# An attention convolution over y scratch rows: 136 places a row, smaller group constants, and a last tile of two output rows

## The diff under test

A row of the scratch goes from 130 to 136 float16 places a half, so that one channel's row is 544 bytes instead of 520. The borders that GpSimd clears are one place on the left and seven on the right. Room is made in SBUF: two 128x256 group constants become one 128x2x32 selector, the statistics are summed per group by matmuls with 32 columns, and VectorE picks the two channels' values of each partition with a multiply and a reduce; `r0up` has 32 columns and is spread to channels in four operations instead of two; `eye16` has 192 columns instead of 384; `ystage` has no half-empty buffers for the v block. In the last of the 22 tiles, taps, splits and transposes cover two output rows instead of six.

```diff
-WP = W + 2
+WP = W + 8
...
-        eye16 = sb("eye16", [P, 2, C], f16)
+        eye16 = sb("eye16", [P, C], f16)
...
-        ystage = view(12480, P, [NB, LOAD_ROWS, 2, WP], f16)
-        y2v = [view(22880 + s * GV * 2 * WP * 2, P, [GV, 2, WP], f16) for s in range(2)]
+        ystage = view(13056, P, [NQ * LOAD_ROWS + LOAD_ROWS + HALF, 2, WP], f16)
+        y2v = [view(22848 + s * GV * 2 * WP * 2, P, [GV, 2, WP], f16) for s in range(2)]
...
-        grp_a = sb("grp_a", [P, 2 * P])
-        grp_b = sb("grp_b", [P, 2 * P])
+        gsel = sb("gsel", [P, 2, GROUPS])
+        picked = sb("picked", [P, 2, GROUPS])
...
+        def rows_made(it, s):
+
+            return H - (TILES - 1) * TOUT if isinstance(it, int) and it == ITERS - 1 and s else TOUT
...
-            clear_borders(0, NB)
+            clear_borders(ystage, ((0, 1), (1 + W, WP)))
...
-                k = b * TILES + it * 2 + s
+                k, nr = b * TILES + it * 2 + s, rows_made(it, s)
...
-                    nc.scalar.activation(tile_out(q, 0), tile_in(s, q), ACT.Copy).then_inc(qk_hi, 1)
+                    nc.scalar.activation(tile_out(q, 0, nr), tile_in(s, q, nr), ACT.Copy).then_inc(qk_hi, 1)
...
-            def taps(bank, tile, g_in, g_band):
+            def taps(bank, tile, g_in, g_band, nr):
...
-                            last = nc.tensor.matmul(bank[:, i * BAND:(i + 1) * BAND], tile[:, g_in + i, y_low, dx:dx + W],
-                                                    bands[:, w_low, g_band + i, dx, :], start=n == 0, stop=n == 8,
+                            last = nc.tensor.matmul(bank[:, i * BAND:i * BAND + nr * TC], tile[:, g_in + i, y_low, dx:dx + W],
+                                                    bands[:, w_low, g_band + i, dx, 0:nr * TC], start=n == 0, stop=n == 8,
                                                     skip_group_check=True)
...
                 for s in range(2):
-                    for i, g in enumerate((grp_a, grp_b)):
-                        nc.tensor.matmul(misc[1][:, s * C:(s + 1) * C], colb[:, i, s, :], g[:, 0:C],
-                                         start=i == 0, stop=i == 1, skip_group_check=True)
-                for m in range(2):
-                    for i, g in enumerate((grp_a, grp_b)):
-                        last = nc.tensor.matmul(misc[1][:, 2 * C + 2 * m:2 * C + 2 * m + 2], g[:, m * P:(m + 1) * P],
-                                                col[:, i, :], start=i == 0, stop=i == 1, skip_group_check=True)
+                    for i in range(2):
+                        last = nc.tensor.matmul(misc[1][:, s * GROUPS:(s + 1) * GROUPS], colb[:, i, s, :], gsel[:, i, :],
+                                                start=i == 0, stop=i == 1, skip_group_check=True)
...
-                    transpose_pair(b, it, s, rp)
+                    if rp < rows_made(it, s) // 2:
+                        transpose_pair(b, it, s, rp)
...
                         v_tile(b, it, s, b + 1, units[0:2])
-                        transpose_pair(b, it, s, 2)
                         output_pair(b, it, s, 0)
...
-                link(nc.vector.scalar_tensor_tensor(nbias[:, :], st_m[:, GROUPS:], -1.0, st_v[:, GROUPS:], ALU.mult, ALU.mult))
...
+                for t, per_channel in ((st_v, st_scale), (st_m, ch_mean)):
+                    link(nc.vector.tensor_tensor(picked[:, :, :], gsel[:, :, :], groups(t), ALU.mult))
+                    link(nc.vector.tensor_reduce(per_channel[:, :], picked[:, :, :], AX.X, ALU.add))
+                link(nc.vector.scalar_tensor_tensor(nbias[:, :], ch_mean[:, :], -1.0, st_scale[:, :], ALU.mult, ALU.mult))
+                link(nc.vector.tensor_scalar(r0up[:, :], st_v[:, :], UP, None, ALU.mult))
...
-                    link(nc.vector.tensor_tensor(mt[:, 2 * g:2 * g + 2, :],
-                                                 acc[2 + g][0:HC, 0:2 * C].rearrange("p (h c) -> p h c", h=2),
-                                                 r0up[0:HC, :].rearrange("p (a c) -> p a c", a=1).to_broadcast([HC, 2, C]),
-                                                 ALU.mult))
+                    for i in range(2):
+                        link(nc.vector.tensor_tensor(mt[:, 2 * g + i, :].rearrange("p (n c) -> p n c", c=GC),
+                                                     acc[2 + g][0:HC, i * C:(i + 1) * C].rearrange("p (n c) -> p n c", c=GC),
+                                                     r0up[0:HC, :].rearrange("p (n a) -> p n a", a=1)
+                                                     .to_broadcast([HC, GROUPS, GC]), ALU.mult))
```

More of the change, by code:

```diff
@@ L60, in conv_kernel @@
 def conv_kernel(nc, x, w_qk, w_dw, masks_in, select_in, w_proj_t, temperature, wide_w, wide_t, bias,
-                group_a, group_b, ident_in, res_eye_in, out):
+                group_sel, ident_in, res_eye_in, out):
     f32, f16 = mybir.dt.float32, mybir.dt.float16
@@ L112, in conv_kernel @@
         zeros = sb("zeros", [P, P], f16)
-        space = sb("space", [P, 8840])
+        space = sb("space", [P, 8976])
         def view(at, parts, shape, dt=f32):
@@ L125, in view @@
             return v.rearrange(f"p ({names}) -> p {names}", **{f"d{i}": k for i, k in enumerate(shape)})
-        y2 = [view(at, P, [TG, 2, WP], f16) for at in (22880, 0)]
+        y2 = [view(at, P, [TG, 2, WP], f16) for at in (22848, 0)]
         gs = view(0, HQK, [HEADS, 2 * HQK])
@@ L144, in select @@
             return (select_a[:, i, :], select_b[:, i, :], select_c[:, i, :], (select_e, select_d)[i])[h]
-        colbs = [view(at, P, [2, 2, P]) for at in (0, 16640)]
+        colbs = [view(at, P, [2, 2, P]) for at in (0, 17408)]
         z_out = view(0, P, [CGROUPS, TOUT, 2, CG], f16)
@@ L170, in conv_kernel @@
         col = sb("col", [P, 2, 2])
-        st_m = sb("st_m", [P, GROUPS + 2])
-        st_v = sb("st_v", [P, GROUPS + 2])
-        st_t = sb("st_t", [P, GROUPS + 2])
+        st_m = sb("st_m", [P, GROUPS])
+        st_v = sb("st_v", [P, GROUPS])
+        st_t = sb("st_t", [P, GROUPS])
         nbias = sb("nbias", [P, 2])
         st_scale = sb("st_scale", [P, 2])
-        r0up = sb("r0up", [P, C])
+        ch_mean = sb("ch_mean", [P, 2])
+        r0up = sb("r0up", [P, GROUPS])
         small = sb("small", [HC, HEADS])
@@ L262, in q_unit @@
         def q_unit(n, t, bank):
-            return n, t, bank, t, y_stored[t], n
+            return n, t, bank, ystage[:, t * LOAD_ROWS:(t + 1) * LOAD_ROWS], y_stored[t], n
         def v_unit(n, t, bank, odd, pairs):
-            return n, t, bank, t - NQ if odd else t, yv_stored[t - NQ][odd], pairs
+            row = LOAD_ROWS * ((t - NQ) if odd else t)
+            nr = LOAD_ROWS if BOTH[t] == 16 else HALF
+            return n, t, bank, ystage[:, row:row + nr], yv_stored[t - NQ][odd], pairs
         def q_slot(it, i, late):
@@ L302, in halves, with tile_in, tile_out, value_in @@
                 body((j, 1))
[L304 to L314, removed]
+        def rows_made(it, s):
+            return H - (TILES - 1) * TOUT if isinstance(it, int) and it == ITERS - 1 and s else TOUT
+        def tile_in(s, q, nr):
+            return acc[(s * BANKS_T + q) % 3][:, 0:GPB * BAND].rearrange("p (g r c) -> p r c g", r=TOUT, c=TC)[:, 0:nr]
+        def tile_out(q, low, nr):
+            return qk[:, 0:nr, low, :].rearrange("p r (c g) -> p r c g", g=TG)[:, :, :, q * GPB:(q + 1) * GPB]
+        def value_in(s, q, nr):
+            return acc[(s * BANKS_V + q) % 2][:, 0:GPB * BAND].rearrange("p (g r c) -> p r c g", r=TOUT, c=TC)[:, 0:nr]
+        def value_out(q, low, nr):
             if q * GPB < GVA:
-                v = vrow[:, :, low * CA:(low + 1) * CA].rearrange("p r (c g) -> p r c g", g=GVA)
+                v = vrow[:, 0:nr, low * CA:(low + 1) * CA].rearrange("p r (c g) -> p r c g", g=GVA)
                 return v[:, :, :, q * GPB:(q + 1) * GPB]
-            v = vrow[:, :, 2 * CA + low * CB:2 * CA + (low + 1) * CB]
+            v = vrow[:, 0:nr, 2 * CA + low * CB:2 * CA + (low + 1) * CB]
             return v.rearrange("p r (c g) -> p r c g", g=GV - GVA)
@@ L335, in conv_kernel @@
         PRODUCTS = [(0, 0, 0), (0, 1, 0), (1, 0, 0), (2, 0, 1), (2, 1, 1)]
-        N_CONST = 14
+        N_CONST = 13
         BELOW = Y_ROWS - H - 1
@@ L346, in _ @@
             for dst, src in (
-                (grp_a[:, :], group_a), (grp_b[:, :], group_b), (ident[:, :], ident_in),
+                (gsel[:, :, :], group_sel), (ident[:, :], ident_in),
                 (eye_tmp, res_eye_in),
@@ L414, in store_y @@
             def store_y(b, slot):
-                for n, t, _, buf, stored, _ in slot:
+                for n, t, _, slab, stored, _ in slot:
                     c0, c1 = BLOCKS[t]
@@ L424, in store_y @@
                     if c1 - c0 == P:
-                        sp.dma_start(dst, ystage[:, buf, :, :, :].rearrange("p r s w -> p r (s w)")).then_inc(stored, 16)
+                        sp.dma_start(dst, slab.rearrange("p r s w -> p r (s w)")).then_inc(stored, 16)
                     else:
```

(65 more changed lines are left out.)

14 lines of the change are left out of this document (7 added, 7 removed).

## What the kernel has to compute

```python
# x: (8, 192, 128, 128) float32
def L0(x, w_qkv, w_dw, temperature, w_proj):          # heads = 4, hc = 48
    qkv = einsum('bchw,oc->bohw', x, w_qkv)            # 192 -> 576 channels
    qkv = depthwise_conv_3x3(qkv, w_dw, padding='SAME')
    q, k, v = split(qkv, 3, axis=1)                    # each (b, 4, 48, 128*128)
    q, k = l2norm(q), l2norm(k)                        # over the pixels
    attn = softmax(einsum('bhcn,bhdn->bhcd', q, k) * temperature)
    return einsum('bchw,oc->bohw', (attn @ v).reshape(b, c, h, w), w_proj)

# _gn: group norm, 32 groups of 6 channels
x = x + L0(_gn(x), ...)
x = x + L1(_gn(x), weights, bias)   # depthwise, circular over the whole width
```

## Where the time went without the edit

| | before |
|---|---|
| time, median of 3 (lowest to highest) | 6090.37 us (6085.15 to 6104.34) |
| profiled execution: its time / its span | 6149.86 us / 6148.2 us |
| PE busy | 5553.8 us, 90% of the span |
| PE weight loads (overlap PE) | 4778.6 us, 78% |
| VectorE / ScalarE / GpSimd busy | 3781.6 / 2914.8 / 1667.9 us |
| DMA moved | 1297.09 MB, mean 211 GB/s |
| DMA packets | 1087707, of which 116017 under 512 B and 885249 under 2 KB |
| taps (L888), matmuls | 57024, 2587.4 us busy |
| `y_scratch` stores | 768 of 260.0 KB, median 8.3 us to landing |
| `y_scratch` loads | 176 of 780.0 KB, 88 of 1560.0 KB, median 6.2 and 7.4 us |

### Its profile

One profiled execution on the slowest core, in us unless ns is written; L12 is line 12 of the kernel. 1 busy time (PEld: TensorE's weight loads), 2 busy tenths in 40 slices (PEclk: granted clock), 3 DMA queues, 4 the chain that ended last, 5 costly groups with the idle time before them and its releaser, 6 DMA issues. The chain is left out here.

```text
span 6148.2 us, 226620 instructions
## 1 busy us (share of the span) xinstructions
PE 5553.8 (90%) x88338; PEld 4778.6 (78%) x88338; DVE 3781.6 (62%) x7960; ACT 2914.8 (47%) x6260; POOL 1667.9 (27%) x1682
## 2 busy tenths in 40 slices
PE   0899999998999899988999899989999999977787
PEld 0688878887888788877888788878887788867777
DVE  6565665566556665665566665665566665555666
ACT  0453444444444444344444444444434454457777
POOL 7102620074005500461016300650046103721111
PEclk8999999999999999999999999999999999989999
DMA  5797789777987789778977798778867895579998
GB/s 154 192 219 201 209 196 218 203 216 178 222 218 194 192 218 219 195 192 194 222 199 204 180 221 206 207 184 215 221 193 191 216 220 161 168 227 290 303 299 284
DMA packets 1087707, 1297.09 MB, mean 211 GB/s; under 512 B 116017, under 2 KB 885249, under 8 KB 1067649
## 3 DMA queue, kind: packets, MB, share of 16 engines
q1 hardware_dynamic: 1061504, 1187.94, 73.5%
q0 software_dynamic: 25600, 100.67, 5.6%
HBM read 774.16 MB, written 514.22 MB: 210 GB/s over the span
## 5 line engine op out<-in xcount | busy, mean ns | idle before, releaser
L888 PE MATMUL bank<-bands,space 128*128 128x96 f16 x57024 | 2587.4, 207 | 98.3 <-issue 47.8
L888 PEld LDWEIGHTS bank<-bands,space 128*128 128x128 f16 x57024 | 2503.8, 98 | 166.9 <-issue 68.8
L1228 DVE TENSOR_TENSOR space<-bank,space 128x512 f16<-128x512 f32 (+1 forms) x1280 | 805.3, 636 | 585.2 <-ACT space L712 584.7
L712 ACT ACTIVATE space<-bank 128x512 f16<-128x512 f32 (+1 forms) x1280 | 714.5, 558 | 788.3 <-PE bank L873 387.9
L1242 DVE TENSOR_TENSOR rows_sp<-bank,rows_sp 128x384 f16<-128x384 f32 x1056 | 572.2, 555 | 716.3 <-ACT rows_sp L728 709.7
L728 ACT ACTIVATE rows_sp<-bank 128x384 f16<-128x384 f32 x1056 | 511.3, 490 | 1034.9 <-PE bank L888 1031.0
L665 POOL MEMSET space<- 128x384 f32 x8 | 3.3, 418 | 3085.0 <-DVE m L1325 3085.0
L873 PE MATMUL bank<-xa_hi,w 128*128 (+1 forms) x2048 | 617.4, 383 | 70.9 <-DVE xb L1221 62.2
L1608 ACT ACTIVATE mixed_out<-bank,shift,t_sd 128x128 f32<-128x128 f32 x1536 | 554.0, 475 | 170.6 <-PE bank L1590 111.9
L873 PE MATMUL bank<-xb,w 128*128 (+1 forms) x2048 | 614.4, 382 | 0.0
L656 POOL TENSOR_TENSOR sq<-space 128x384 f32<-128x384 f32 x512 | 422.9, 826 | 669.2 <-ACT space L746 622.1
(11 more groups left out here) (159 smaller groups left out, 8545.0 us busy)
## 6 DMA issues: line engine op xcount, KB each, us to landing
y_scratch<-space SPq DMA_DIRECT2D x768, 260.0 KB, 8.3
space<-y_scratch SPq DMA_DIRECT2D x176, 780.0 KB, 6.2
space<-y_scratch SPq DMA_DIRECT2D x88, 1560.0 KB, 7.4
space<-yv_scratch SPq DMA_DIRECT2D x176, 780.0 KB, 4.4
stage<-in_x SPq DMA_DIRECT2D x480, 256.0 KB, 4.6
zin<-z_scratch SPq DMA_DIRECT2D x64, 1536.0 KB, 7.9
out<-mixed_out POOLq DMA_DIRECT2D x64, 1536.0 KB, 9.1
z_scratch<-space SPq DMA_DIRECT2D x168, 576.0 KB, 5.1
```

The source lines that it names most:

```text
L712: nc.scalar.activation(ystage[:, buf, 0:nr, 0, 1:1 + W], rows(bank[:, 0:nr * W]), ACT.Copy).then_inc(y_hi, 1)
L888: last = nc.tensor.matmul(bank[:, i * BAND:(i + 1) * BAND], tile[:, g_in + i, y_low, dx:dx + W], bands[:, w_low, g_band + i, dx, :], start ...
L1228: nc.vector.tensor_tensor(ystage[:, buf, 0:nr, 1, 1:1 + W], rows(bank[:, 0:nr * W]), ystage[:, buf, 0:nr, 0, 1:1 + W], ALU.subtract).then_ ...
```

## Expected

The prediction took TensorE to bound the first layer and summed 40 + 10 + 12 - 5 = 57 us saved, giving 6033 us, between 5985 and 6085 us 8 times in 10.

## On the chip

The kernel now needs 1.4% less time.

| | before | after |
|---|---|---|
| time, median of 4 runs (lowest to highest) | 6089.4 us (6085.15 to 6104.34) | 6003.6 us (5997.26 to 6010.83) |
| profiled execution: its time / its span | 6149.86 / 6148.2 us | 6004.77 / 6003.1 us |
| PE busy; span less PE busy | 5553.8; 594.4 us | 5481.7; 521.4 us |
| DMA moved, mean | 1297.09 MB, 211 GB/s | 1330.54 MB, 222 GB/s |
| `y_scratch` store, median to landing | 8.3 us | 4.7 us |

The ratio of the times is 0.9855, with a 95% interval of 0.9835 to 0.9875: the change took 86 us away. The profiled execution of before is some 60 us above its timed median, that of after is not. So the difference of these two traces overstates the gain, and sizes are taken from timed runs and from the experiments' traces.

A forecast was written before the change was run, and what follows sets the result against it.

The forecast's parts named there:

- The short matmuls: Last tile of each image: 2592 matmuls at 32 columns, assumed 27 ns instead of 42.4 ns each, save 40 us.
- The transposes: Two of three transpose pairs go in each image's last tile: 16 us in all, counted as 10 us.
- The statistics: They lose 192-column float32 matmuls, saving 12 us, less about 5 us for VectorE's six added links in a chain.
- The step that failed: First layer's stores and loads: 4.6% more bytes raise DMA share from 0.90 to 0.94; piece speed would matter little.
- The rival: DMA engines limit the q phases; 4.6% more bytes stretch them 2% to 3%, near 6120 us; chance of slower 0.08.

## Afterwards

### Why the kernel got faster, and which step of the prediction missed

The kernel took 86 us less, 0.9855 of before. The forecast was 57 us less (6033 us, between 5985 and 6085). Its direction and range held; its sum left out one of the two main causes.

**The main causes.** TensorE bounds the first layer, and two things gave it time. First, the last of 22 tiles streams 32 columns a matmul instead of 96. With the six-row tile alone put back the kernel took 6054.87 us (0.9920 of before), where the changed kernel has 0.9855, and 0.9823 when its scratches are moved by a harmless 32 bytes. With the six-row tile and 520-byte pieces both back it took 6091.2 us, against 6034.58 us with only the 520-byte pieces. That makes the short tile 40 to 59 us. Second, 544-byte pieces all start and end on a multiple of 32 bytes, so the stores of y land sooner and what waits for them goes on sooner. With 520-byte pieces alone put back the kernel took 6034.58 us (0.9890), which makes this 21 to 41 us. The rest of the change, mainly the smaller constants with their shorter matmuls, is 9 us (6091.2 against 6100.52 us, ratio 0.9981, interval 0.9966 to 0.9995).

**The short matmuls (predicted 40 us).** The step took 27 ns for 32 columns against 42.4 ns for 96, times 2592. The 27 ns were an assumption for 64 columns; the row behind it shows a distance of 0.02 us. The trace shows starts 25.0 ns apart. The Trainium skill, "TensorE: Matmul & The Clock Gate", in "Wait — 56ns, not 53.3ns?", has a floor of about 25 ns between starts however few the columns are, and names 32 columns among its cases; this trace agrees, with 25.0 ns. Two thirds fewer columns therefore save only 41% of the time between starts. By these starts alone it would be 45 us, but a gap of 0.87 us opened in the last tile after 152 short matmuls. Read from the tiles themselves, gap included, the taps of a last tile took 4.6 us less an image (9.18 against 6.43 us in the q phase, three times 1.53 against 0.91 us in the v phase), 37 us in all, and TensorE's busy time at the taps fell by 37.5 us. The term was nearly right, with two small errors of opposite sign.

**The transposes (predicted 10 us).** Two of three pairs go in the last tile of each image. Their matmuls' busy time is 262.9 us after the change and 270.1 us with the six-row tile put back, and TensorE's waits before them are 84.2 us (43.5 + 40.7) and 92.5 us (54.5 + 38.0): 16 us in rows. Taps and transposes together are some 53 us, within the 40 to 59 that the times give. How much of the transposes' 16 us the time shows is not isolated.

**The statistics (predicted 12 less 5 us).** TensorE's matmuls for them went from 29.1 us (9.4 + 8.5 + 5.9 + 5.3 in the groups of before) to 9.4 us, 19.7 us less where 12 were counted. The time shows 9 us, within 3 to 21, for all that is left of the change. The net fits; the price of VectorE's added links, counted with 5 us, was not measured by itself.

**The step that failed.** The prediction said that it "would matter little" whether pieces of 544 bytes go faster than pieces of 520, as TensorE hardly waits for loads, and let the DMA share rise from 0.90 to 0.94 with the bytes. The share of a q phase fell instead, from 0.86 to 0.74, while the queue moved 2.8% more over the run, and the landing of a store fell from 8.3 to 4.7 us. The step looked at loads only and put the stores at nothing. The stores reach TensorE by longer ways. ScalarE waits for a landed store before it refills a y buffer, VectorE waits for ScalarE, and TensorE for VectorE's split; SyncE waits for landed stores before it issues the loads that read them. In one q phase ScalarE's wait for stores was 42.7 us before, 15.7 us with 520-byte pieces alone put back, and 0.7 us after; SyncE's over the run was 311.2 us with 520-byte pieces and 101.3 us after. The profiled executions of these two kernels differ in TensorE's idle time and not in its busy time: 548.3 us with 520-byte pieces, 521.4 us without, at 5481.8 and 5481.7 us of work. The waits of TensorE had VectorE's name on them, not a DMA's: at the taps 34.7 us in the trace of before and 101.9 us with all pieces moved by 8 bytes. They are gone with 520-byte pieces alone put back, where TensorE's waits at the transposes are longer instead (60.9 against 40.7 us behind the split of v). So the chain over ScalarE is seen from store to TensorE where stores land in 8.3 and 9.1 us; by which wait the 520-byte pieces alone cost their 21 to 41 us is known only in part.

**That it is the alignment was shown, not only argued.** With the same 544-byte pieces, all moved 8 bytes off a multiple of 32 in DRAM, the kernel took 6218.94 us, 1.0185 of before, with 9.1 us to landing; moved 32 bytes it took 5995.48 us with 4.6 us. The loads of the same rows, moved just as much, went from 7.6 to 8.0 us and from 6.5 to 6.6 us: it is the stores. The loads also move much longer pieces (some 6.5 or 13 KB in a row against 544 bytes), so whether it is the direction or the length that spares them is open. The Trainium skill, "DMA: Bandwidth & Descriptors", in "Specifications", asks for at least 512 bytes a transfer for line rate and puts a read-modify-write below that. All pieces here are above it, and their landing still differs by a factor of two: here length alone did not give the rate, and the measurement decides. The Trainium skill, "DMA: Bandwidth & Descriptors", in "How a descriptor splits into AXI transactions", counts the beats of 32 bytes of a transfer from the 256-byte boundary below its start. From that it is an estimate that moving a 544-byte piece by 8 bytes adds one beat, at most 6% (18 for 17). No such share explains a landing that doubles. What a store with partial ends costs inside the DMA engine no run here shows.

**The rival.** The strongest way to a slower kernel was that the DMA engines are in truth at their limit in the q phases, so that 4.6% more bytes a row stretch them. It did not come: the q phase got shorter, 359 to 350 us. Half of its thought holds. The DMA side did hold up the chain, but by how the pieces lie and not by their bytes: at the same 1221.51 MB the share of a q phase is 0.74 with aligned pieces and 0.89 with all of them moved by 8 bytes, and the phase takes 350 and 369 us.

**What stays open.** The trace of before has a longer landing (8.3 us) than the kernel with six-row tile and 520-byte pieces (6.9 us), though both store the same pieces, and it is of an execution 60 us above its median. Whether the constants or that one execution made the difference was not tried, so the runs tie only the fall from 7.0 to 4.7 us to the wide rows, and not the whole of it from 8.3. Whether a start off a multiple of 32 bytes or an end off it makes a store slow is not separated. Why the matmuls themselves took 60 us longer with the pieces moved by 8 bytes, at a mean granted clock of 0.966 against 0.976, was not tried either.

### What to carry to other kernels

A wait with a compute engine's name on it can begin at a store: follow a buffer's whole round, from the write through the landing to the next write and to the loads that read it, before a DMA is called off the path. Where a scratch in DRAM is stored in short pieces, try a row length with which all of them start and end on a multiple of 32 bytes, even where this adds some per cent of bytes; here 544 bytes were worth 21 to 41 us over 520, while 528 bytes could not be told from 544 by the time (6007.89 us, 0.9845). A tile that overhangs the edge should compute only its rows, but its matmuls get cheaper by less than their columns: a third of the columns still took 25.0 of 42.4 ns.

### What the runs showed of the hardware that was not expected

- Stores of 544-byte pieces to DRAM took a median of 4.6 to 4.7 us to landing when all pieces started on a multiple of 32 bytes and 9.1 us when all started 8 bytes behind one. The share of the DMA queue over the run was 67.0% and 74.9% at the same 1221.51 MB. Loads of the same rows, some 6.5 or 13 KB a partition, hardly changed (6.5 to 6.6 us and 7.6 to 8.0 us).
- An 8-byte offset of two scratch tensors cost 3.3% of the whole kernel (1.0185 against 0.9855 of before), more than twice what the whole change gained. Of the 219 us between the two traces 60 us were TensorE's busy time, at a mean granted clock of 0.966 against 0.976.
- Matmuls of 32 columns, each with its own weight load of 128 columns, started 25.0 ns apart; those of 96 columns 42.4 ns.
